# Two-level wavelet attention block with a spectral convolution on eight cores: another order at both ends of the unit loop

## Chip, cores and metric

The kernel runs on the 8 cores of one Trainium2 chip, two cores for each of 4 images. The cores don't talk to each other. The metric is the device time of the slowest core in microseconds (us), as the median of several executions. All data are 32-bit floats.

## What is computed

The input x is 4 images of 128 x 128 x 32 channels. Cut to what matters, the reference is:

```python
def _axial_mhsa(x, p):                  # 4 heads of 32
    for axis in (1, 2):                 # columns, then rows
        X = _layernorm(x, g, b)
        Q, K, V = (X @ wq + bq), (X @ wk + bk), (X @ wv + bv)
        A = softmax(Q K^T * KD ** -0.5) # along this axis
        x = (A V) @ wp + bp
    return x

for _ in range(2):                      # analysis: 128 -> 64 -> 32
    w = _dwt2(cur); hps.append(w[..., C:]); cur = w[..., :C]
cur = cur + 0.25 * _axial_mhsa(cur, lp)
for l in (1, 0):                        # synthesis
    mixed = einsum('gd,bhwdc->bhwgc', mix_w[l], hps[l])   # 3 bands
    hp_out = hps[l] + gain * _axial_mhsa(mixed, hp)
    cur = _idwt2([cur, hp_out])
# then along one image axis: moving average (trend), and per channel
# irfft(W[c] @ rfft(cur - trend)[:64]) + trend
```

## The kernel before, in words

**Units.** A core owns half an image. All attention is cut into 48 *units* (`STEPS` = 48), two (or in the later segments one) for each *pair* of chunks, and the units stand in seven segments: columns of the fine bands, of the coarse bands, then rows of the coarse and of the fine bands. The last 12 units (36 to 47) are rows of the fine bands 0, 1 and 2, four pairs each, and pair and unit go together there.

**One long software pipeline.** The order of each engine is written out by hand in a function `unit_step(n)`, called for n = -4 to 47. In step n the TensorE (PE) does `scores(n)`, `transposed_weights(n-2)`, `queries(n+1)`, the transposed tokens of the pair two units ahead, `outputs(n-3)` and `attended(n-2)`. VectorE (DVE) does `scores_less_max(n)` (the two operations `row_max` and `prob`) and `scale_heads(n-3)` (`recip`, `by_head`). ScalarE (ACT) copies between PSUM and SBUF (`q_t`, `z_t`, `prob_t` in two halves, `u_t`) and takes the exponential of `prob`. GpSimd (POOL) normalizes the tokens (`x_centered`, `x_square`, `z`, `values`) and sums the heads (`head_pairs`, `out_ring`). The SyncE queue (SP) stores `out_ring` and loads. An engine works strictly in this order, and each operation waits on semaphores for what it reads.

**The start.** While x arrives in four pieces, the weights are multiplied on PE, DVE makes the wavelet bands `high`, and `mixed_fine` band 0 piece by piece (`first_mixture`). The spectral work of the end is cut into 8 channel groups: `mode_dft_product(g)` (PE, 4 products into PSUM), `copy_mode_dft(g)` (ACT), `spectral_product(g)` (PE) and for groups 0 and 1 `copy_spectral(g)` (ACT). Groups 0 and 1 (`HEAD_GROUPS` = 2) are done at the start, the products of `mode_dft_product` in steps -4 and -2, so ahead of the first scores, and `scores(0)` waits for their copies since they lie in banks of `ps_score`.

**The end.** After step 47 come the rest of units 45 to 47, with the products of groups 2 and 3 between them, then for groups 2 to 7 spectral products (PE) and `add_trend` (DVE). Unit 47 is summed by DVE into `last_ring`, stored to `fine_out` in DRAM and loaded again in another layout (`load_attention`, into `x_rows`), since rows and columns change places. Only with this last load can `last_columns(k)` (DVE: `x_rows`, `row_sums`; POOL: `row_sums`), the 32 last products of PE (four rounds, L1421), and the copies and stores of the output follow. In the SP queue stores of a unit and the load of the unit before it take turns, and half of the last store is issued by ACT.

PSUM has 8 banks: `ps_score` 4, `ps_out` 2, `ps_pair` 2 (`ps_u`, `ps_q`).

## Time and profile before

| | |
|---|---|
| median of 3 runs | 285.31 us (285.29 to 286.31) |
| the profiled execution | 284.88 us |
| spans of the cores 0 to 7 in it | 277.1, 283.0, 275.8, 278.2, 282.7, 276.5, 276.7, 278.0 us |
| mean granted TensorE clock, cores 0 to 7 | 0.999, 0.968, 0.987, 0.990, 0.958, 0.999, 0.987, 1.000 |
| PE, DVE, ACT, POOL busy (core 4) | 91%, 78%, 67%, 51% of the span |
| DMA | 12.94 MB, mean 46 GB/s (core 4) |

A span is the time from the first to the last instruction of a core. The profiled execution is 1.88 us longer than its longest span (core 1), which is what lies around the program. Cores 1 and 4 are 4.5 us and more behind the other six. All cores run the same program on data of the same size.

### The profile page before, as it was taken

To read this page: it belongs to the slowest core of one execution; us is meant where nothing else is said; L and a number is where in the kernel's file an instruction comes from. 1 tells how busy PE (TensorE), PEld (TensorE's weight loads), DVE (VectorE), ACT (ScalarE), POOL (GpSimd) and SP (SyncE) were. 2 spreads that over 40 slices of the span, in tenths; PEclk is the share of its full clock that TensorE was granted. 3 is DMA by queue.
4 is the path that set the end of the run, shared out by engine and by line. 5 is a ranking of instruction groups with operands and counts; after the bars stand their busy time and mean duration, and the time that the engine had idled before them with its cause. 6 is when DMAs were issued, how large, how long until landed. Compare 5 with 4: busy or idle time off the path is not lost.

```text
span 282.7 us, 11440 instructions; the slowest of 8 cores (275.8 to 283.0 us)
## 1 busy us (share of the span) xinstructions
PE 257.9 (91%) x4680; PEld 225.5 (80%) x4680; DVE 221.0 (78%) x356; ACT 190.7 (67%) x408; POOL 145.1 (51%) x230
## 2 busy tenths in 40 slices
PE   0896979999998999999999999999999999989885
PEld 0785967877787887889898888879998888878874
DVE  2797856999996887696577878969687899994664
ACT  3852395788776677866776878877677878767221
POOL 5272452458363364675445454756666666623222
PEclk9997596999997999999999999999999999988999
DMA  6870000072101011101111122222212311122213
GB/s 147 204 153 2 0 5 2 0 152 39 21 12 21 8 16 21 17 12 16 21 23 22 44 52 40 47 48 45 47 49 44 84 31 30 31 51 57 36 33 148
DMA packets 36959, 12.94 MB, mean 46 GB/s; under 512 B 32075, under 2 KB 34635, under 8 KB 36908
## 3 DMA queue, kind: packets, MB, share of 16 engines
q1 hardware_dynamic: 36620, 12.19, 21.0%
q8 instruction: 37, 0.61, 0.9%
q14 instruction: 14, 0.11, 0.2%
q10 hardware_dynamic: 288, 0.03, 0.1%
HBM read 6.71 MB, written 4.19 MB: 39 GB/s over the span
## 4 chain that ended last, share of the span: by engine, by line
PE 55%; DVE 26%; ACT 7%; issue 5%; DMA 4%; SPq 2%; POOL 0%; ACTq 0%; POOLq 0%; DVEq 0%
PE ps_pair L1269 13%; PE ps_out L1358 12%; PE ps_score L1295 11%; PE ps_pair L1339 8%; DVE row_max L796 6%; DVE prob L800 5%; PE ps_out L1313 5%; DVE by_head L824 3%; DMA x_rows<-in_x 3%; PE ps_pair L1253 2%; PE ps_score L1421 2%; ACT prob L1085 1%; DVE mixed_fine L731 1%; ACT u_t L985 1%; DVE recip L819 1%
## 5 line engine op out<-in xcount | busy, mean ns | idle before, releaser
L796 DVE TENSOR_REDUCE row_max<-ps_score 128x16 f32<-128x1024 f32 (+1 forms) x48 | 52.2, 1087 | 19.8 <-PE ps_score L1295 19.4
L985 ACT ACTIVATE prob_t<-ps_out 128x512 f32<-128x512 f32 (+1 forms) x94 | 45.8, 540 | 29.2 <-PE ps_out L1313 29.1
L1295 PEld LDWEIGHTS ps_score<-z_t,q_t 32*128 32x128 f32 (+1 forms) x1664 | 48.5, 182 | 18.2 <-issue 17.0
L1269 PE MATMUL ps_pair<-z_t,w_score 128*128 128x128 f32 x384 | 58.8, 299 | 3.8 <-ACT u_t L985 2.8
L1295 PE MATMUL ps_score<-z_t,q_t 32*128 32x64 f32 (+2 forms) x1664 | 54.7, 272 | 3.3 <-ACT mode_dft L985 2.2
L1269 PEld LDWEIGHTS ps_pair<-z_t,w_score 128*128 128x128 f32 x384 | 49.5, 202 | 7.7 <-issue 5.1
L1358 PE MATMUL ps_out<-w_out,u_t 128*128 128x132 f32 x384 | 53.7, 285 | 1.6 <-ACT prob_t L985 0.8
L800 DVE TENSOR_TENSOR prob<-ps_score,row_max 128x1024 f32<-128x1024 f32 (+1 forms) x48 | 52.4, 1091 | 1.6
L1085 ACT ACTIVATE prob<-prob 128x1024 f32<-128x1024 f32 (+1 forms) x48 | 45.6, 950 | 10.4 <-DVE prob L800 10.2
L1358 PEld LDWEIGHTS ps_out<-w_out,u_t 128*128 128x128 f32 x384 | 49.2, 198 | 2.0 <-ACT u_t L985 1.0
L679 POOL TENSOR_TENSOR head_pairs<-by_head 128x256 f32<-128x256 f32 x47 | 37.4, 796 | 11.2 <-DVE by_head L824 11.2
L1339 PE MATMUL ps_pair<-prob_t,values 64*32 64x256 f32 (+3 forms) x1280 | 38.4, 302 | 2.8 <-ACT z_t L1070 1.5
L985 ACT ACTIVATE q_t<-ps_pair 128x512 f32<-128x512 f32 x48 | 28.7, 598 | 15.6 <-PE ps_pair L1269 15.4
L824 DVE TENSOR_TENSOR by_head<-ps_out,recip 128x512 f32<-128x512 f32 x48 | 33.2, 692 | 1.7
L985 ACT ACTIVATE u_t<-ps_pair 128x512 f32<-128x512 f32 x48 | 28.2, 588 | 7.5 <-PE ps_pair L1339 6.9
L1313 PE MATMUL ps_out<-wide_in,prob 64*128 64x64 f32 x656 | 31.2, 234 | 0.4
L638 POOL TENSOR_TENSOR values<-z,ones_column 128x256 f32<-128x256 f32 x32 | 19.8, 620 | 20.8 <-PE ps_pair L1339 20.7
L819 DVE RECIPROCAL recip<-ps_out 128x16 f32<-128x16 f32 x48 | 12.2, 254 | 22.7 <-PE ps_out L1358 22.4
L1339 PEld LDWEIGHTS ps_pair<-prob_t,values 64*32 64x32 f32 (+1 forms) x1280 | 20.9, 107 | 10.5 <-issue 7.9
L1313 PEld LDWEIGHTS ps_out<-wide_in,prob 64*128 64x128 f32 x656 | 24.8, 142 | 3.8 <-ACT prob L1085 1.2
L669 POOL TENSOR_TENSOR z<-x_centered,x_rstd 128x256 f32<-128x256 f32 x16 | 10.1, 629 | 30.5 <-ACT x_rstd L1124 30.5
L686 POOL TENSOR_TENSOR out_ring<-head_pairs 128x128 f32<-128x128 f32 x47 | 21.5, 457 | 5.6
(110 smaller groups left out, 288.3 us busy)
## 6 DMA issues: line engine op xcount, KB each, us to landing
x_rows<-in_x SPq DMA_DIRECT2D x8, 256.0 KB, 7.1
fine<-out_ring SPq DMA_DIRECT2D x48, 32.0 KB, 2.0
x_in<-fine SPq DMA_DIRECT2D x24, 64.0 KB, 2.6
out<-row_diffs SPq DMA_DIRECT2D x4, 256.0 KB, 2.2
x_rows<-fine_out SPq DMA_DIRECT2D x12, 64.0 KB, 2.5
fine_out<-out_ring SPq DMA_DIRECT2D x44, 16.0 KB, 1.7
coarse_rows<-low SPq DMA_DIRECT2D x4, 128.0 KB, 3.6
x_rows<-high SPq DMA_DIRECT2D x2, 256.0 KB, 3.9
```

The costliest lines, as they stand in the source:

```text
L679: nc.gpsimd.tensor_tensor(head_pairs[:, 0:span], heads[:, 0:span], heads[:, span:2 * span], ALU.add).then_inc(s_pairsum, 1)
L686: nc.gpsimd.tensor_tensor(to, lines(head_pairs[:, 0:PART]), lines(head_pairs[:, PART:span]), ALU.add).then_inc(s_outc, 1)
L796: nc.vector.tensor_reduce(most, src, AX.X, ALU.max).then_inc(s_max, 1)
L800: nc.vector.tensor_tensor(dst, src, wide, ALU.subtract).then_inc(s_sub, 1)
L824: nc.vector.tensor_tensor(by_head_bank, outs[:, :, :, 0:CH], by_bank.unsqueeze(3).to_broadcast([PART, 2, 2 * UNITS, CH]), ALU.mult).then_i ...
L985: copy = lambda out, src, scale=1.0: nc.scalar.activation(out, src, ACT.Copy, scale=scale)
L1085: nc.scalar.activation(part, part, ACT.Exp).then_inc(s_exp, 1)
L1269: last = mm(out, w_score[:, g.weights, head], tokens, start=True, stop=True)
L1295: last = mm(ps_score[rows, s, to:to + g.length], q_t[chans, u % 2, asking], z_t[chans, p % 2, keys], start=True, stop=True)
L1313: last = nc.tensor.transpose(ps_turned(u)[:, upper, HALF * k:HALF * (k + 1)], prob[rows, u % 2, PART * k:PART * (k + 1)], identity[rows, r ...
L1339: last = mm(to, values[keys, p % VALUES, CHUNK * cp + s], prob_t[keys, u % 2, asked], start=True, stop=True)
L1358: last = mm(ps_out[:, head // 2, HEAD_OUT * (head % 2):HEAD_OUT * (head % 2 + 1)], u_t[:, u % 2, PART * head:PART * (head + 1)], w_out[:, ...
```

## The change

Start of the loop:

- `mode_dft_product(0)` and `(1)` move from steps -4 and -2 to step 0, behind `queries(1)`, and into the two banks of `ps_out`. Their copies by ACT move to step 0 behind `q_t`. `scores(0)` no longer waits for them. `spectral_product` moves behind the transposed tokens, groups 0 and 1 now in steps 0 and 1 (before: 0 and 2).
- On DVE, `first_mixture(2)` moves from step -1 (ahead of `scores_less_max(0)`) to step 0 (behind it). Row sum, first level and mixture of piece 3 move from steps 0, 0, 1 to steps 1, 1, 2.
- The four copies into the first output weights `w_out` move from ACT (steps 1 and 2) to POOL (step 1).
- The first term of the mixture of band 1 was one ACT operation on 128x1024 in step 2. It becomes four on 128x256 in steps 2, 4, 6 and 8.

End:

- `mode_dft_product(2)` moves into step 47, into the unused halves of the banks of `ps_pair`, and its copy ahead of the last exponential. The products of group 3 come behind `outputs(47)`.
- The transposed weights of units 46 and 47 both go to the banks of `ps_score`, so 46 no longer waits for `ps_out`. Those of unit 46 are copied by DVE (one copy of 128x1024) instead of ACT.
- `attended(47)` goes to `ps_score[:, 2:4]` and comes directly behind `attended(46)`. `outputs(46)` goes to `ps_score[:, 0:2]`.
- All four parts of the last store are issued by ACT. In the SP queue the loads of the last four pairs (band 2) stand behind all stores.

```diff
-MODE_STEPS = {-4: 0, -2: 1}
-SPECTRAL_STEPS = {0: 0, 2: 1}
-FIRST_WEIGHT_STEPS = {1: (0, 1), 2: (2, 3)}
+MODE_STEPS = {0: (0, 1)}
+SPECTRAL_STEPS = {0: 0, 1: 1}
+FIRST_WEIGHT_STEP = 1
+PAIR_TERM_STEPS = {2: 0, 4: 1, 6: 2, 8: 3}
...
-        ps_turned = lambda u: ps_out if u < STEPS - 1 else ps_score
-        ps_mode = lambda g: ps_score[:, 2 + g % 2]
+        ps_turned = lambda u: ps_out if u < STEPS - 2 else ps_score[:, 0:2] if u == STEPS - 2 else ps_score[:, 2:4]
+        ps_attended = lambda u: ps_pair if u < STEPS - 1 else ps_score[:, 2:4]
+        ps_heads = lambda u: ps_score[:, 0:2] if u == STEPS - 2 else ps_out
+        ps_mode = lambda g: ps_out[:, g] if g < HEAD_GROUPS else ps_score[:, 2 + g % 2]
+        ps_spare = ps_pair[:, :, 2 * PART:4 * PART]
...
-                if p >= 1:
+                if 1 <= p < PAIRS - 3:
                     load_attention(p - 1)
-            load_attention(PAIRS - 1)
+
+            for p in range(PAIRS - 4, PAIRS):
+                load_attention(p)
...
+                if n == FIRST_WEIGHT_STEP:
+                    pool.wait_ge(s_wcenter, 1)
+                    pool.wait_ge(s_lastbands, 1)
+                    for part in range(UNITS):
+                        if part:
+                            pool.wait_ge(s_wfirst, part)
+                        rows, cols = slice(CH * part, CH * (part + 1)), slice(AUG * part, AUG * part + CH)
+                        nc.gpsimd.tensor_copy(w_out[rows, HIGH, :, cols], w_centered[rows, HIGH]).then_inc(s_wfirst, 1)
...
+            dve.wait_ge(s_u, STEPS - 3)
+            dve.wait_ge(s_pt, STEPS - 1)
+            turned = prob_t[:, (STEPS - 2) % 2].rearrange("p (k upper q) -> p upper k q", upper=2, q=HALF)
+            nc.vector.tensor_copy(turned, ps_turned(STEPS - 2).rearrange("p upper (k q) -> p upper k q", q=HALF)).then_inc(s_dveturn, 1)
...
-                    pe.wait_ge(s_mdftc, HEAD_GROUPS)
...
+                if u == STEPS - 3:
+                    pe.wait_ge(s_mdftc, HEAD_GROUPS + 1)
...
             for g in range(HEAD_GROUPS, GROUPS):
+                if g + 1 < GROUPS:
+                    mode_dft_product(g + 1)
                 spectral_product(g)
-                if g + 2 < GROUPS:
-                    mode_dft_product(g + 2)
```

PE's program at the start, before. L1226 is `mode_dft_product` (two groups), L1253 the transposed tokens, L1269 `queries`, L1240 and L1241 `spectral_product`, L1295 `scores`:

```order
L1216 MATMUL ps_out<-bp_part,ones_row 128x128
L1226 MATMUL ps_score<-matrices,mode_w 128x128 x8
L1253 MATMUL ps_pair<-wide_in,z 128x128 x2
L1269 MATMUL ps_pair<-z_t,w_score 128x128 x4
L1240 MATMUL ps_out<-matrices,wide_in 128x128
...
L1241 MATMUL ps_out<-matrices,mode_dft 128x128
L1295 MATMUL ps_score<-z_t,q_t 128x64 x16
```

The same place in the changed program, whose lines are others (L1248 for L1226, L1272 for L1253, L1288 for L1269, L1259 and L1260 for L1240 and L1241, L1313 for L1295):

```order
L1233 MATMUL ps_out<-bp_part,ones_row 128x128
L1272 MATMUL ps_pair<-wide_in,z 128x128 x2
L1288 MATMUL ps_pair<-z_t,w_score 128x128 x4
L1313 MATMUL ps_score<-z_t,q_t 128x64 x16
L1288 MATMUL ps_pair<-z_t,w_score 128x128 x4
L1248 MATMUL ps_out<-matrices,mode_w 128x128 x8
L1272 MATMUL ps_pair<-wide_in,z 128x128 x2
L1259 MATMUL ps_out<-matrices,wide_in 128x128
```

The first scores now stand ahead of the mode products and of the first spectral product, the second scores behind both.

VectorE around step 0 of the changed program (`row_max`, `prob` are the scores less their maximum, `mixed_fine` is `first_mixture(2)`, `w_centered` the centered output weights):

```order
L826 TENSOR_REDUCE x_var<-x_square 128x8
L810 TENSOR_REDUCE row_max<-ps_score 128x16
L814 TENSOR_TENSOR prob<-ps_score,row_max 128x1024
L744 TENSOR_SCALAR mixed_fine<-high,mix 128x256
L745 SCALAR_TENSOR_TENSOR mixed_fine<-high,mix,mixed_fine 128x256 x2
L819 TENSOR_REDUCE x_sum<-mixed_fine 128x8
L821 TENSOR_SCALAR x_shift<-x_sum 128x8
L850 TENSOR_REDUCE w_sum<-high_weights 128x4
L852 SCALAR_TENSOR_TENSOR w_centered<-w_sum,high_weights 128x128
L810 TENSOR_REDUCE row_max<-ps_score 128x16
```

Before, the two `mixed_fine` rows stood directly behind `x_var`, and `row_sums` and `high` of piece 3 between `x_shift` and `w_sum`.

PE's program at the end, before (L1313 transposed weights, L1358 `outputs`, L1339 `attended`), from the transposed weights of unit 46:

```order
L1313 MATMUL ps_out<-wide_in,prob 128x64 x16
L1313 MATMUL ps_score<-wide_in,prob 128x64 x16
L1226 MATMUL ps_score<-matrices,mode_w 128x128 x4
L1358 MATMUL ps_out<-w_out,u_t 128x132 x4
L1339 MATMUL ps_pair<-prob_t,values 32x4x32 x16
L1226 MATMUL ps_score<-matrices,mode_w 128x128 x4
L1358 MATMUL ps_out<-w_out,u_t 128x132 x4
L1339 MATMUL ps_pair<-prob_t,values 32x4x32 x16
L1358 MATMUL ps_out<-w_out,u_t 128x132 x4
L1241 MATMUL ps_pair<-matrices,mode_dft 128x128 x4
L1226 MATMUL ps_score<-matrices,mode_w 128x128 x4
```

And in the changed program (L1331 transposed weights, L1383 `outputs`, L1362 `attended`); the mode products of group 2 stand earlier there, in step 47:

```order
L1331 MATMUL ps_score<-wide_in,prob 128x64 x32
L1383 MATMUL ps_out<-w_out,u_t 128x132 x4
L1362 MATMUL ps_pair<-prob_t,values 32x4x32 x16
L1362 MATMUL ps_score<-prob_t,values 32x4x32 x16
L1383 MATMUL ps_score<-w_out,u_t 128x132 x4
L1383 MATMUL ps_out<-w_out,u_t 128x132 x4
L1248 MATMUL ps_score<-matrices,mode_w 128x128 x4
L1260 MATMUL ps_pair<-matrices,mode_dft 128x128 x4
```

Two groups of mode products no longer stand between the operations of the last three units.

## Rows read from the trace of the kernel before

**Rows 1.** All cores: span and mean granted TensorE clock.

```profile
core 1: 283.0 us, clock 0.968
core 3: 278.2 us, clock 0.990
```

**Rows 2.** Core 1, PE by stretches: length, busy, granted clock, DMA share, GB/s.

```profile
22.60:24.70 2.10, 0.33 (x3) 1.00 0.00 0
26.00:36.00 10.00, 9.74 (x70) 0.50 0.00 0
```

**Rows 3.** The page (core 4): granted clock in 40 slices, tenths.

```profile
PEclk9997596999997999999999999999999999988999
```

**Rows 4.** Core 1, PE in order of time: start, length, operation, [idle before].

```profile
24.76 1.12 PE L1295 MATMUL ps_score<-z_t,q_t 32*128 32x64 f32 x32 [1.83 <-ACT mode_dft L985]
```

**Rows 5.** Core 0, PE in order of time, at the start.

```profile
15.20 3.78 PE L1226 MATMUL ps_score<-matrices,mode_w 128*128 128x128 f32 x16
19.97 2.05 PE L1269 MATMUL ps_pair<-z_t,w_score 128*128 128x128 f32 x8 [0.57 <-ACT z_t L1070]
25.82 1.16 PE L1269 MATMUL ps_pair<-z_t,w_score 128*128 128x128 f32 x8
```

**Rows 6.** Core 0, DVE in order of time, units 0 to 4.

```profile
23.04 0.40 DVE L812 TENSOR_REDUCE x_var<-x_square 128x8 f32<-128x256 f32 x1
...
25.95 1.22 DVE L796 TENSOR_REDUCE row_max<-ps_score 128x16 f32<-128x1024 f32 x1 [0.96 <-PE ps_score L1295]
...
39.30 1.22 DVE L796 TENSOR_REDUCE row_max<-ps_score 128x16 f32<-128x1024 f32 x1 [1.43 <-PE ps_score L1295]
...
42.97 0.26 DVE L819 RECIPROCAL recip<-ps_out 128x16 f32<-128x16 f32 x1 [0.86 <-PE ps_out L1358]
...
45.03 1.21 DVE L796 TENSOR_REDUCE row_max<-ps_score 128x16 f32<-128x1024 f32 x1
```

**Rows 7.** Core 1, DVE: the row maximum of unit 4.

```profile
50.35 1.22 DVE L796 TENSOR_REDUCE row_max<-ps_score 128x16 f32<-128x1024 f32 x1 [0.30 <-PE ps_score L1295]
```

**Rows 8.** Core 0, ACT: second half of the first weights, band 1's first term.

```profile
38.46 0.64 ACT L985 ACTIVATE w_out<-w_centered 32x128 f32<-32x128 f32 x2
39.12 1.15 ACT L1051 ACTIVATE mixed_fine<-high,mix 128x1024 f32<-128x1024 f32 x1
```

**Rows 9.** Core 0, POOL: z of pair 0 and of pair 2.

```profile
15.82 0.82 POOL L669 TENSOR_TENSOR z<-x_centered,x_rstd 128x256 f32<-128x256 f32 x1 [3.28 <-ACT x_rstd L1124]
...
34.93 0.61 POOL L669 TENSOR_TENSOR z<-x_centered,x_rstd 128x256 f32<-128x256 f32 x1 [2.73 <-ACT x_rstd L1124]
```

**Rows 10.** Core 1, PE in order of time, at the end.

```profile
255.06 0.71 PE L1313 MATMUL ps_out<-wide_in,prob 64*128 64x64 f32 x16 [1.03 <-DVE by_head L824]
...
263.20 1.05 PE L1241 MATMUL ps_pair<-matrices,mode_dft 128*128 128x128 f32 x8
...
270.35 2.01 PE L1241 MATMUL ps_pair<-matrices,mode_dft 128*128 128x128 f32 x16
273.69 1.19 PE L1421 MATMUL ps_score<-spectral,row_sums 128*64 128x128 f32 x16 [1.33 <-POOL row_sums L715]
```

**Rows 11.** Core 1, DVE in order of time, at the end.

```profile
258.30 0.26 DVE L819 RECIPROCAL recip<-ps_out 128x16 f32<-128x16 f32 x1 [3.38 <-PE ps_out L1358]
...
264.88 0.29 DVE L962 TENSOR_TENSOR last_ring<-head_pairs 128x128 f32<-128x128 f32 x1
...
272.08 0.42 DVE L893 SCALAR_TENSOR_TENSOR x_rows<-x_rows 64x256 f32<-64x256 f32 x1 [1.73 <-DMA x_rows<-fine_out]
```

**Rows 12.** Core 1, the SP queue's DMA issues in order of time.

```profile
263.39 1.29 SPq L559 DMA_DIRECT2D x_rows<-fine_out  x1
264.73 1.83 SPq L533 DMA_DIRECT2D fine_out<-out_ring  x4
```

**Rows 13.** Core 1, the chain that ended last: start, length, what.

```profile
268.20 1.56 DMA fine_out<-last_ring
269.83 2.23 DMA x_rows<-fine_out
```

128 lines of the change are left out of this document (69 added, 59 removed).

## The prediction

> **What bounds the kernel now.** I read the spans of the cores first, since the slowest core is the metric. Core 1 needs 283.0 us, the slowest core of the other group, core 3, 278.2 [rows 1]. Core 4 is like core 1 (282.7 in the table). So 4.8 us of the time belong to two cores out of eight that run the same program, and the second view says why: PE by stretches shows core 1 busy for only 0.33 of 2.10 us (22.6 to 24.7), and after that stretch ten microseconds at 0.50 of the clock, 1.2 GHz for 2.4 [rows 2]. That idle stretch ends in `scores(0)`, which waited 1.83 us for ACT's copy `mode_dft` [rows 4]; ACT could only make that copy after the x_log of pair 1. Core 0 does the same step without a fall of the clock. The price is best read on DVE at one fixed place, the row maximum of unit 4: 45.03 on core 0, 50.35 on core 1 [rows 6, 7], 5.3 us. The span keeps nearly all of it.
>
> On a core without the fall, the third view (DVE in order of time) shows what is to be had at the start. After the variance of pair 1 (ends at 23.44) DVE waits 0.96, 1.43 and 0.86 us until unit 4, together 3.25 [rows 6]. Behind unit 4 DVE is nearly full for a long time and PE after it, so an earlier unit 4 moves everything behind it.
>
> The fourth view is the end of core 1. Three chains run side by side there. PE waits 1.03 us for `by_head` ahead of the transposed weights of unit 46 and goes from 255.06 to 263.20 through the last units, then does ten groups of four products until 272.36 (270.35 + 2.01), 0.92 us each [rows 10]. DVE ends `last_ring` at 265.17 [rows 11]. The last part of it is stored at 268.20 + 1.56, and the load takes 2.23 [rows 13], so DVE gets it at 272.08 [rows 11]. The first of the last products starts 1.61 us later, at 273.69 [rows 10]. The DMA chain ends last, PE's spectral chain is only 1.3 us behind it.
>
> **The start, step by step, on core 0.** PE's first matmuls run at half pace although the clock column says 1.00: the 16 of the mode products take 3.78 us, `queries` 2.05 on core 0 and later 1.16 [rows 5]; on core 1, 16 of the same size take 2.01 at the end [rows 10].
>
> Without the mode products, the tokens of pair 0 can be transposed when z is there, at 16.7 (15.82 + 0.82 [rows 9]) instead of 18.98 (15.20 + 3.78), so `queries(0)` starts 2.2 earlier than at 19.97. It runs from 17.8 to 19.9, and with 0.6 for ACT's copy `scores(0)` from 20.5 to 22.5 (1.12 times the same ratio), `queries(1)` to 24.4, all at half pace. So the scores are ready before DVE has the variance, and the wait of 0.96 goes. DVE then has 5.3 us of its own work (two operations of 1.22, first mixture 1.6, which is 25.95 - 0.96 - 23.44, and 1.3 that I take for four small ones) and could start the row maximum of unit 1 at 28.7. But PE now has the mode products in front of `scores(1)`: from 24.4, at 3.78 if the clock is still low, at 2.01 if it has risen; then tokens, the spectral group (two times 0.92) and the scores (1.12). They end at 29.6 to 31.3. **A new wait of 0.9 to 2.5 us** thus takes the place of the first one. The waits of 1.43 and 0.86 hang on ACT: it carried 0.64 and the same again for the weights, and 1.15 for band 1's first term, ahead of the copy that `queries(4)` waits for [rows 8]. Of these 2.4 us it keeps about 0.4, one quarter term. Both waits should go but for some 0.3. Gain on an undisturbed core: 3.25 - 0.3 - (0.9 to 2.5), so 0.5 to 2.1; I take 1.5, since the clock rose on most cores before the end of such a dense stretch.
>
> At nothing I cost: the four copies on POOL. No row shows such a copy; between 0.1 and 0.8 each it is at most 3.2 us, against a wait of 2.73 ahead of z of pair 2 [rows 9]. I take 2, hidden; at 3.2 plus the late `w_centered`, z of pair 2 and with it `attended(0)` are late by up to 1 us, which is inside the low end of the gain. The three quarter terms in steps 4 to 8 (0.4 each) lie on ACT, which isn't the bound there. DVE's first mixtures only change places.
>
> The Trainium skill (TensorE: Matmul & The Clock Gate, "What's actually happening") says that the slow clock is the default and activity releases it. The half pace of the first matmuls above agrees. It speaks against this change: 3.8 us of dense products leave the stretch ahead of the first scores. What that would do is the second rival below, worked out from the rows.
>
> **The end, step by step, on core 1.** (a) Transposing unit 46 into `ps_score` needs no `by_head`: -1.03. (b) Two groups of mode products leave the last units, -1.84; the first lies in step 47 in front of `outputs(44)`, where PE waits for ACT's `prob_t`. (c) `prob_t` of unit 46 on DVE: a row maximum over the same 1024 columns of PSUM takes 1.22 [rows 6]; between 0.7 and 1.5, I take 1.22. DVE was idle for 3.38 us before the next `recip` [rows 11], which pays for it; without that cover it would be 1.2 on the path. (d) `attended(47)` directly behind 46 saves a wait for `u_t`, but POOL's sums of units 45 and 46 and DVE's own `add_attention` (1.2) take turns with it; no gain. So `outputs(47)` ends about 2.9 earlier, at 260.3, and `last_ring` at 262.3 instead of 265.17.
>
> DMA chain: four issues by ACT at 1.83 for four [rows 12] until 264.1, 1.56 to land, 2.23 for the load [rows 13]: **268.0 instead of 272.06.** SP is done with its stores by then (two times 1.83 from about 260) and its loads stand ready; a long issue like the 1.29 [rows 12] costs 0.85 once. Before, SP was at unit 46's stores at 264.73 and thus late for the last one. PE chain: one group more to do than before (group 3's mode products), 260.3 + 11 x 0.92 = **270.4 instead of 272.36**. ACT's copy of group 4 comes behind its four issues, at 264.7, which is just when PE wants it. The last products need both: 268.0 + 1.61 = 269.6, and 270.4. So they start at 270.4 instead of 273.69: **gain 3.3**, bounded by 1.8 (only b works) and 4.1 (DMA chain alone).
>
> **Sum.** The largest span of a core without the fall is 278.2. 278.2 - 1.5 - 3.3 = 273.4. Around the span lie 1.88, and the median is 0.43 over the profiled execution's 284.88: 275.7. Core 4 shows one more slice at 0.7 of the clock, around 88 us [rows 3], worth up to 1.5; such a dip can hit any of eight cores, so I add 0.6. **276.3 us**, 3.2% less.
>
> The difference that counts is whether the fall of the clock in the start goes. For it: the idle stretch in front of it is filled, by `queries(1)` and the mode products, with no wait for ACT. After the clock rises PE has work back to back up to unit 2, and the later gap (unit 3) is the one that ACT's relief shortens.
>
> **Rivals.**
>
> 1. *The fall stays, at another place.* Six cores of eight did not fall with nearly the same gaps, so what falls depends on more than the program. PE's gap around `attended(0)` remains about 1 us. One core that loses its 4.8 is enough: 283.0 - 1.5 - 3.3 + 1.88 + 0.43 = 280.5. Chance 0.22.
> 2. *The clock rises late* (the skill's rule above). Mode products, tokens and the spectral group all at half pace: the new wait is 2.5 or more on the slowest core, gain at the start 0 to 0.5 instead of 1.5: 277.5. Chance 0.18.
> 3. *The end gives half.* ACT's queue (four issues in front of the mode copies) or long issues on SP hold the last load or the spectral groups by 1.7: 278.0. Against it: PE's chain has 0.8 us more than the DMA chain. Chance 0.10.
> 4. *Slower.* At half pace PE takes 1.8 times as long (2.05 to 1.16 [rows 5]); the 48 steps fill some 230 us, 4.8 each with PE 91% busy, so a step costs 3.4 more. If sparse PE work from 15.7 to 20.5 and no dense stretch kept the clock low into the fourth step, so three steps more than core 1 has today, it would be 280.5 + 3 x 3.4 = 290.7. From two steps more on (287.3) it is slower than before. Core 1 and the others rose within one dense stretch, so 0.03.
>
> The forecast itself has 0.45, and its own range is 274.5 to 277.2. The remaining 0.02 is for a gain larger than all of it.
>
> **Numbers.** Range 274.2 to 281.0: it holds the forecast, rivals 2 and 3, and most of rival 1. Under 0.5% (1.4 us) a measurement of this kernel hardly tells from no change. Faster 0.94, same 0.03 (rival 1 with an end that gives little), slower 0.03.
>
> **What the profile after would show.** Spans of the eight cores within 3 us and no 0.50 stretch before 60 us (clock term). DVE's row maximum of unit 0 without a wait, of unit 1 with one of 0.9 to 2.5, of unit 4 at about 43.5 on an undisturbed core (start). `last_ring` 2.8 us earlier against the last unit's row maximum, the last load landing before PE's last spectral group, and the first L1421-like product directly behind that group (end). I am wrong if a core still shows half clock for over 5 us in the start, if the row maximum of unit 3 still waits over 1 us, or if PE idles between its spectral groups and the last products.

## The result, and the profile after

The kernel after takes **277.82 us** (median of 6 runs, 276.19 to 280.11) against 285.43 before (285.29 to 286.31): ratio 0.9726, 95% interval 0.9672 to 0.9779. A second series, below, gave 277.10 (276.63 to 278.68), ratio 0.9737. Some executions show all cores of a die at a lower clock throughout; ratios, intervals and counts of runs here leave them out. The forecast was 276.3 with a range of 274.2 to 281.0. The profiled execution itself took 276.6, its slowest core 274.8.

The spans of all cores after. Rows 1 had 283.0 on core 1 and 278.2 on core 3:

```profile
core 0: 274.8 us, clock 0.996
core 1: 273.6 us, clock 0.997
core 2: 274.2 us, clock 0.992
core 3: 272.9 us, clock 0.998
core 4: 274.7 us, clock 0.991
core 5: 274.8 us, clock 0.992
core 6: 274.1 us, clock 1.000
core 7: 274.3 us, clock 0.996
```

The two late cores are gone. All eight lie within 1.9 us, and the page (core 5) has only one slice left at a lower clock, around 82 to 89 us; the falls in slices 4 to 7 of [rows 3] aren't there:

```profile
PEclk9999999999997999999999999999999999999999
```

PE by stretches on core 5 (length, busy, granted clock, DMA share, GB/s). The first two are the stretches of [rows 2]: 2.10 busy of 2.10 instead of 0.33, and full clock instead of 0.50. The third is the dip that remains:

```profile
22.60:24.70 2.10, 2.10 (x11) 1.00 0.03 8
26.00:36.00 10.00, 9.56 (x136) 1.00 0.00 1
82.00:86.00 4.00, 3.68 (x22) 0.61 0.13 17
```

PE in order of time at the start of core 5, to be held against [rows 4, 5]. Everything up to the mode products runs at half pace, and the clock rises within them (16 in 2.30, where half pace gave 3.78 and full pace 2.01):

```profile
17.55 2.05 PE L1288 MATMUL ps_pair<-z_t,w_score 128*128 128x128 f32 x8 [0.57 <-ACT z_t L1089]
20.33 1.98 PE L1313 MATMUL ps_score<-z_t,q_t 32*128 32x64 f32 x32 [0.73 <-issue]
22.25 2.08 PE L1288 MATMUL ps_pair<-z_t,w_score 128*128 128x128 f32 x8
24.11 2.30 PE L1248 MATMUL ps_out<-matrices,mode_w 128*128 128x128 f32 x16
...
28.35 1.12 PE L1313 MATMUL ps_score<-z_t,q_t 32*128 32x64 f32 x32
```

DVE on the same core: the row maxima of units 0, 1, 3 and 4, for [rows 6]. The first has no wait, the second has the new one, the third 0.23 instead of 1.43:

```profile
22.97 1.21 DVE L810 TENSOR_REDUCE row_max<-ps_score 128x16 f32<-128x1024 f32 x1
...
29.54 1.23 DVE L810 TENSOR_REDUCE row_max<-ps_score 128x16 f32<-128x1024 f32 x1 [1.25 <-PE ps_score L1313]
...
38.13 1.23 DVE L810 TENSOR_REDUCE row_max<-ps_score 128x16 f32<-128x1024 f32 x1 [0.23 <-PE ps_score L1313]
...
43.04 1.21 DVE L810 TENSOR_REDUCE row_max<-ps_score 128x16 f32<-128x1024 f32 x1
```

On the eight cores the wait before unit 1 is 1.14 to 1.26 (cores 2, 4, 5) or 1.98 to 2.29 (the other five), by whether the clock rose during or after the mode products; unit 4 starts at 42.28 to 44.20.

POOL's copies of the first output weights on core 5, with the operations around them ([rows 9] is before). Four take 1.33 us, and z of pair 2 still waits for ACT behind them:

```profile
30.35 1.33 POOL L705 COPY w_out<-w_centered 32x128 f32<-32x128 f32 x4
34.49 0.61 POOL L674 TENSOR_TENSOR z<-x_centered,x_rstd 128x256 f32<-128x256 f32 x1 [2.81 <-ACT x_rstd L1143]
```

The end of core 5 on PE, for [rows 10], and on DVE, for [rows 11]. The row maximum of unit 47 starts at 245.21 here and at 251.56 on core 1 before, so times are to be compared from there. The first product at 253.89 stands directly behind `outputs(47)`, as the one at 263.20 did before:

```profile
253.89 1.05 PE L1248 MATMUL ps_score<-matrices,mode_w 128*128 128x128 f32 x8
...
259.08 1.16 PE L1260 MATMUL ps_pair<-matrices,mode_dft 128*128 128x128 f32 x8 [0.56 <-ACT mode_dft L1007]
...
262.76 2.01 PE L1260 MATMUL ps_pair<-matrices,mode_dft 128*128 128x128 f32 x16
264.70 1.18 PE L1447 MATMUL ps_score<-spectral,row_sums 128*64 128x128 f32 x16
```

```profile
248.65 1.22 DVE L971 COPY prob_t<-ps_score 128x1024 f32<-128x1024 f32 x1
250.67 0.26 DVE L835 RECIPROCAL recip<-ps_out 128x16 f32<-128x16 f32 x1 [0.80 <-PE ps_out L1383]
...
256.14 0.29 DVE L984 TENSOR_TENSOR last_ring<-head_pairs 128x128 f32<-128x128 f32 x1
...
262.79 0.42 DVE L909 SCALAR_TENSOR_TENSOR x_rows<-x_rows 64x256 f32<-64x256 f32 x1
```

DVE's wait of 1.73 us for the DMA of `x_rows` is gone, and the last products start directly behind PE's last spectral group. What PE still loses there is the 0.56 us for ACT's copy of mode group 4.

One more thing went at the end, and the rows ahead of the prediction don't show it. Before, PE waits 0.84 us in step 47, ahead of `outputs(44)`, on every core, and on cores 2, 4 and 6 the clock falls once more there. Core 2 before, in order of time and as a stretch:

```profile
245.06 1.99 PE L1358 MATMUL ps_out<-w_out,u_t 128*128 128x132 f32 x8 [0.84 <-ACT prob_t L985]
```

```profile
245.50:248.50 3.00, 2.87 (x45) 0.50 0.55 123
```

In the changed program the products of mode group 2 fill that place (core 5):

```profile
245.04 1.16 PE L1248 MATMUL ps_pair<-matrices,mode_w 128*128 128x128 f32 x8
```

On the cores that fall there, `last_ring` starts 13.84 to 13.87 us after row maximum 47, on the other five 13.32 or 13.33. In the profiles of the five kernels with the old end (before, and experiments 1, 3, 4 and 5) 14 of 40 cores fall there, in those of the nine with the new end none of 72. No run changes this gap alone.

Cut at three fixed places, the slowest cores of both kernels compare so. For each: start of row maximum of unit 4; from there to that of unit 47; from there to the first of the last products; from there to the end of the span.

| core | unit 4 | to unit 47 | to the last products | to the end | span |
|---|---|---|---|---|---|
| before, core 1 (falls) | 50.35 | 201.21 | 22.13 | 9.31 | 283.0 |
| before, core 3 | 45.21 | 200.72 | 22.10 | 10.17 | 278.2 |
| after, core 5 | 43.04 | 202.17 | 19.49 | 10.10 | 274.8 |

### The profile page after: what moved, and what is told of

It is laid out like the page before. It is cut to its first block, busy times and chain, and to the rows that moved or that the text cites. A ratio compares the mean times of both kernels' runs of the same rounds, so it can differ in the third digit from the quotient of the medians.

```text
span 274.8 us, 11444 instructions; the slowest of 8 cores (272.9 to 274.8 us)
## 1 busy us (share of the span) xinstructions
PE 250.9 (91%) x4680; PEld 219.1 (80%) x4680; DVE 221.8 (81%) x357; ACT 189.2 (69%) x405; POOL 145.7 (53%) x234
## 4 chain that ended last, share of the span: by engine, by line
PE 54%; DVE 26%; ACT 7%; issue 6%; DMA 3%; SPq 1%; POOL 1%; ACTq 1%; DVEq 0%; POOLq 0%
PE ps_pair L1288 13%; PE ps_score L1313 10%; PE ps_out L1383 10%; PE ps_pair L1362 8%; DVE row_max L810 7%; DVE prob L814 6%; PE ps_out L1331 4%; DVE by_head L840 4%; DMA x_rows<-in_x 3%; PE ps_pair L1272 2%; PE ps_score L1447 2%; ACT prob L1104 1%; PE ps_pair L1260 1%; ACT u_t L1007 1%; DVE recip L835 1%
## 5 line engine op out<-in xcount | busy, mean ns | idle before, releaser
L1007 ACT ACTIVATE prob_t<-ps_out 128x512 f32<-128x512 f32 (+1 forms) x92 | 44.8, 539 | 27.4 <-PE ps_out L1331 27.3
L1288 PE MATMUL ps_pair<-z_t,w_score 128*128 128x128 f32 x384 | 57.5, 295 | 3.7 <-ACT u_t L1007 3.0
L1313 PEld LDWEIGHTS ps_score<-z_t,q_t 32*128 32x128 f32 (+1 forms) x1664 | 47.8, 180 | 15.9 <-issue 15.3
L1313 PE MATMUL ps_score<-z_t,q_t 32*128 32x64 f32 (+2 forms) x1664 | 54.0, 270 | 1.6 <-issue 0.7
L1288 PEld LDWEIGHTS ps_pair<-z_t,w_score 128*128 128x128 f32 x384 | 48.4, 198 | 7.8 <-issue 4.2
L1383 PE MATMUL ps_out<-w_out,u_t 128*128 128x132 f32 x376 | 51.1, 280 | 0.0
L1383 PEld LDWEIGHTS ps_out<-w_out,u_t 128*128 128x128 f32 x376 | 46.8, 193 | 0.1
L1362 PE MATMUL ps_pair<-prob_t,values 64*32 64x256 f32 (+3 forms) x1248 | 37.0, 297 | 2.0 <-ACT z_t L1089 0.7
L1007 ACT ACTIVATE q_t<-ps_pair 128x512 f32<-128x512 f32 x48 | 28.7, 598 | 10.4 <-PE ps_pair L1288 10.1
L1331 PE MATMUL ps_out<-wide_in,prob 64*128 64x64 f32 x640 | 29.7, 229 | 0.2
L1362 PEld LDWEIGHTS ps_pair<-prob_t,values 64*32 64x32 f32 (+1 forms) x1248 | 20.1, 105 | 9.5 <-issue 6.0
L1331 PEld LDWEIGHTS ps_out<-wide_in,prob 64*128 64x128 f32 x640 | 23.5, 138 | 3.1 <-ACT prob L1104 0.4
L657 POOL TENSOR_TENSOR x_centered<-mixed_fine,x_shift 128x256 f32<-128x256 f32 x12 | 8.1, 677 | 29.4 <-issue 19.7
```

The lines of the kernel that those rows point to most:

```text
L1007: copy = lambda out, src, scale=1.0: nc.scalar.activation(out, src, ACT.Copy, scale=scale)
L1288: last = mm(out, w_score[:, g.weights, head], tokens, start=True, stop=True)
L1313: last = mm(ps_score[rows, s, to:to + g.length], q_t[chans, u % 2, asking], z_t[chans, p % 2, keys], start=True, stop=True)
L1331: last = nc.tensor.transpose(ps_turned(u)[:, upper, HALF * k:HALF * (k + 1)], prob[rows, u % 2, PART * k:PART * (k + 1)], identity[rows, r ...
L1362: last = mm(to, values[keys, p % VALUES, CHUNK * cp + s], prob_t[keys, u % 2, asked], start=True, stop=True)
L1383: last = mm(ps_heads(u)[:, head // 2, HEAD_OUT * (head % 2):HEAD_OUT * (head % 2 + 1)], u_t[:, u % 2, PART * head:PART * (head + 1)], w_ou ...
```

## The experiments

Ratios are to runs of the kernel before on the same chip (285.0, 285.0 and 284.8 in the three series). Experiments 1, 2, 3 and 7 are one series, 4, 6, 8 and 9 the second, 5, 10, 11 and 12 the third. Each run has a clock for every core, so a count over all cores of all runs tells more than one profile. In the profiles every core with two falls in the start has a mean clock of 0.976 or less. The reverse need not hold: core 5 of experiment 5 has 0.979 with one fall in the start and two later ones. **85 of 272** core-runs of the kernel before are below 0.98.

**1. The start alone.** The kernel before with the mode products in step 0, the weights on POOL and band 1's term by pairs; the end as before.

```diff
-MODE_STEPS = {-4: 0, -2: 1}
+MODE_STEPS = {0: (0, 1)}
-FIRST_WEIGHT_STEPS = {1: (0, 1), 2: (2, 3)}
+FIRST_WEIGHT_STEP = 1
+PAIR_TERM_STEPS = {2: 0, 4: 1, 6: 2, 8: 3}
```

> The kernel before with the start of the change alone (mode groups 0 and 1 in step 0, first output weights on GpSimd, band 1's first term by pairs); the end stays as it was. If the fall of the clock on cores 1 and 4 came from the idle stretch ahead of the first scores, it is gone: slowest core 277 to 278.5 us, median about 279 (285.4 less 5 for the fall, less 0.8 to 1.5 for the start itself), no stretch of 0.50 before 60 us on any core, and a wait of 1 to 2.3 us before the row maximum of unit 1. If instead the fall of the clock comes whatever the start does, or only moves, the time stays above 283. The dip around 80 to 88 us may stay on some cores, 1.5 us each.

279.48 us (278.88 to 279.79), ratio 0.9807 (0.9772 to 0.9842). No core of 48 is below 0.98 (least: 0.986), and no core shows 0.50 before 60 us. As expected; only the wait before the row maximum of unit 1 reaches 2.67 us, where 1 to 2.3 was expected.

**2. The end alone.** The kernel before with units 46 and 47 in the score banks, `prob_t` of unit 46 on DVE, four stores on ACT and the loads behind them.

```diff
-        ps_turned = lambda u: ps_out if u < STEPS - 1 else ps_score
+        ps_turned = lambda u: ps_out if u < STEPS - 2 else ps_score[:, 0:2] if u == STEPS - 2 else ps_score[:, 2:4]
```

> The kernel before with the end of the change alone; the start stays as it was. My theory: cores 1 and 4 still lose 5 us to the clock behind their first scores and gain 2.6 at the end, so the slowest core is at 280.4 and the median at about 282.8; and start alone and end alone add up to the whole (285.4 to 277.8). Rival, that the two parts share a gain or that the end is worth the 3.3 us forecast: 282.1 or less, or a sum that misses the whole by over 0.7.

281.50 us (279.39 to 283.09), ratio 0.9885 (0.9827 to 0.9942). The falls stayed: cores 0 and 5 at 0.976 and 0.974, 9 of 32 below 0.98. The median is below the 282.8 expected and inside the rival's 282.1 or less, but the interval of the ratio holds both. From row maximum 47 to the last products the cores need 19.83 us in the mean, 19.87 after and 22.06 before, so no more than in the whole. The two parts multiply to 0.9694 and the whole has 0.9726 and 0.9737: together they promise some 1 us more than the whole gives, within the intervals. What no theory had expected is *where* the cores fell: core 0 not from 26 us as in [rows 2], but between 30.8 and 34.3, and again between 41.0 and 47.9. The second fall is no novelty. The kernel before has it too, on core 1 from 42.8 to 49.7 and on core 4 from 41.2 to 48.1, and the prediction didn't look there. Core 1 before, the same view as [rows 2]:

```profile
42.50:49.50 7.00, 6.11 (x64) 0.52 0.01 2
```

**3. One filler.** The prediction laid the fall to the idle stretch ahead of `scores(0)`. The kernel before, with that stretch filled:

```diff
+                if n == 0:
+                    for c in range(6):
+                        mm(ps_score[:, c // 4, PART * (c % 4):PART * (c % 4 + 1)], mode_w[:, c], dft, start=True, stop=True)
                 unit_step(n)
```

> The kernel before, with nothing of the change: only six useless products of 128 by 128 (mode weights by the dft matrix, written where the scores of unit 0 are written next) on TensorE between the first spectral products and the first scores, in the place where cores 1 and 4 stood idle for 1.8 us. They take 1.4 us at full pace. If that idle stretch is what brings the clock down, no core falls to 0.50 before 60 us and the cores come within 3 us of each other: slowest core 278 to 279.7 us, median 279.5 to 281.5, faster than before although the kernel does more. Rival (the fall has to do with the order of the other engines' work, with DMA, or with heat of the preceding work): cores 1 and 4 still at 0.50 from 26 us and the time 285 to 287.

285.65 us (285.20 to 287.88), ratio 1.0056 (1.0023 to 1.0089): not faster, rather **0.6% slower**, with 54 of 72 below 0.98. That the idle stretch ahead of `scores(0)` is the only one that matters is thus refuted. PE on core 5 by stretches (length, busy, clock, DMA share, GB/s) shows what takes its place:

```profile
29.60:31.00 1.40, 0.09 (x1) 1.00 0.00 0
32.50:35.50 3.00, 3.00 (x17) 0.50 0.00 0
39.90:41.30 1.40, 0.00 (x0) 1.00 0.00 0
42.50:48.50 6.00, 5.78 (x64) 0.51 0.00 0
```

Another idle stretch, another fall, twice. Five of the eight cores show this pair (0, 2, 4, 5 and 7), and all eight fall once more between 83 and 94 us, so that units 4 to 47 take 202.0 to 202.8 us where six cores before take 200.7 to 200.9; why all eight, stays open. The two rows of the same core that end those stretches:

```profile
31.08 1.12 PE L1295 MATMUL ps_score<-z_t,q_t 32*128 32x64 f32 x32 [1.39 <-DVE prob L800]
...
41.37 0.67 PE L1339 MATMUL ps_pair<-prob_t,values 64*32 64x256 f32 x16 [1.48 <-ACT z_t L1070]
```

The gap of 1.38 or 1.39 ahead of `scores(1)` is there on cores 0, 2, 3, 5, 6 and 7 before as well, without a fall in that execution, so it doesn't decide alone. But on every core of the traces that fell in the start, a gap of 1.38 to 2.21 ends 0.3 to 2.1 us ahead of the first fall, and one of 1.48 or 1.49 stands ahead of every second fall. On cores 1 and 4 before, the first of them is the gap ahead of `scores(0)`, as the prediction had it (1.83 and 2.21); ahead of `scores(1)` these two waited only 0.26. In the kernel after no gap from 18 to 60 us is longer than 0.75.

**4. Both long gaps filled.** The kernel of experiment 3, and five products more in the gap ahead of `scores(1)`:

```diff
+                if n == 1:
+                    for c in range(5):
+                        mm(ps_out[:, 1, PART * (c % 4):PART * (c % 4 + 1)], mode_w[:, c], dft, start=True, stop=True)
```

> The kernel before, with useless products of 128 by 128 in both long gaps of TensorE's start: six between the first spectral products and scores of unit 0 (as in the run with one filler) and five ahead of scores of unit 1, where every core stood idle for 1.4 us. The run with the first filler alone had 1.39 us idle ahead of scores of unit 1 on all eight cores, and five of them fell to 0.50 behind it and a second time behind a gap of 1.48. If any gap of some 1.4 us in the start can bring the clock down and the change gained its 5 us by closing that one too, no core falls between 20 and 60 us here, no clock is below 0.985, and the median is 280 to 281.5 us (285.0 less 5 for the fall, and up to 1.4 for a filler on cores whose clock rises late). Rival (idle time has nothing to do with it; the order of work on the other engines has): falls on five of eight cores again and 285 or more.

**The falls in the start are gone**: none of 88 core-runs below 0.98, and in the profile no core is under full clock from 22 to 60 us, though not one line of the change is in it. Core 5, the same view as above:

```profile
22.00:50.00 28.00, 24.78 (x419) 1.00 0.01 3
```

The time was 283.04 us (281.20 to 284.75), ratio 0.9940 (0.9904 to 0.9976): 1.7 us faster, less than the 3.5 to 5 expected. The profile shows both reasons. The fillers delay cores whose clock rises late (unit 4 at 45.8 to 46.6 on cores 0, 2 and 3, where [rows 6] has 45.03). And four of eight cores fell once at 84 to 89 us, cores 4 and 5 again at 248 in the gap of the old end, core 2 again at 222:

```profile
222.00:228.00 6.00, 6.00 (x100) 0.73 0.20 36
```

Its way from unit 4 to unit 47 took 204.77 us, 200.7 without falls.

**5. ACT's relief alone.** The kernel before with the weights on POOL, the term by pairs and the later mixtures; the mode products stay where they were.

```diff
-BAND_MIX_STEPS = {1: 2, 2: 17}
+BAND_MIX_STEPS = {2: 17}
-FIRST_MIX_STEPS = {-3: 1, -1: 2, 1: 3}
+FIRST_MIX_STEPS = {-3: 1, 0: 2, 2: 3}
```

> The kernel before with only that part of the start that takes work off ScalarE: first output weights copied by GpSimd, band 1's first term by pairs, the later row sums and mixtures; the mode products stay ahead of the first tokens. Both kernels' rows say what this part is worth: row maximum of unit 1 to that of unit 4 is 14.17 us before and 13.50 after, so row maximum of unit 0 to unit 4 should be 18.4 us here on cores without a fall (19.08 before). The gaps ahead of scores of units 0 and 1 (1.3 to 2.2 and 1.39 us) stay, so some cores still fall to 0.50 in the start, and the median is only 0 to 1 us below before. Rival, that the relief of ScalarE is what removed the falls: no core below 0.985 and 279 to 280.

280.96 us (279.09 to 281.81), ratio 0.9859 (0.9804 to 0.9913), **3.8 us faster**: between the two theories, and far more than mine allowed. Only 2 of 48 core-runs are below 0.98. Three cores in the profile (3, 4 and 5) did fall behind their gap of 1.38, but only once in the start. Core 3:

```profile
27.23 1.12 PE L1300 MATMUL ps_score<-z_t,q_t 32*128 32x64 f32 x32 [1.38 <-DVE prob L810]
28.28 1.51 PE L1274 MATMUL ps_pair<-z_t,w_score 128*128 128x128 f32 x8
...
36.85 0.67 PE L1344 MATMUL ps_pair<-prob_t,values 64*32 64x256 f32 x16 [0.75 <-ACT z_t L1076]
```

```profile
29.00:32.00 3.00, 3.00 (x16) 0.50 0.00 0
36.00:50.00 14.00, 13.18 (x243) 1.00 0.01 4
```

From row maximum 0 to 4 these three cores need 18.94 or 18.95 us, the five without a fall 18.58 or 18.59. **With ScalarE relieved, one fall of 3.5 us costs 0.4 us, and no second one follows.** In the old queue it costs more, and the second fall adds to it. In experiment 3, where the first fall is as long, core 5 reaches `attended(0)` 12.92 us after row maximum 0 and core 3, without a fall, after 11.59: 1.3 us for the first fall. At row maximum 4 it is 22.23 against 19.09, so 1.8 more with the second. On core 1 before, whose first fall is 10.4 us long, the two parts are 3.15 (14.72 against 11.57 on core 0) and 2.2.

What lies between, as far as the rows show, is ACT's queue. In the kernel before, the copies of the weights run just ahead of `prob_t`, `q_t` and the `z_t` for which `attended(0)` waits, and the whole band term (1.15) runs ahead of the next `u_t`. Core 1 before:

```profile
37.90 0.63 ACT L985 ACTIVATE w_out<-w_centered 32x128 f32<-32x128 f32 x2
```

There the gap ahead of `attended(0)` is 1.48 or 1.49, 0.98 on cores without a first fall. With the shorter queue it is 0.75 behind a fall, and the chain breaks. So of the 5.5 us of experiment 1, 3.8 come from this part, as far as two series can be compared. The moved mode products, which leave no gap ahead of `scores(1)`, bring the rest by difference; no run has them alone. This part also holds DVE's later mixtures, and no run separates them from ACT's relief.

**6. The early group.** The kernel after with mode group 0 back ahead of the first tokens.

```diff
-MODE_STEPS = {0: (0, 1)}
+MODE_STEPS = {0: (1,)}
+                if n == -4:
+                    pe.wait_ge(s_matrix, 16)
+                    mode_dft_product(0)
```

> The kernel after, with mode group 0's products back in the idle time ahead of the first tokens, as before the change, and only group 1 in step 0. The first tokens then start 0.8 us later (the four products at half pace end at 17.1 and not by 16.3); the wait of DVE before the row maximum of unit 1 (1.1 to 2.3 us) shrinks by the 1.15 us of one group, or 1.9 at half pace; the clock rises earlier. If that new wait is what kept the start from giving more, row maximum of unit 4 comes 0 to 1 us earlier than the 42.3 to 44.2 of the kernel after and the time is 0 to 1 us less. Rival: TensorE then has a gap ahead of scores of unit 1 again, some cores fall to 0.50 behind it, and the time is 279 or more.

277.59 us (276.64 to 279.84), ratio 0.9756 (0.9712 to 0.9799): no difference. Unit 4 starts at 43.19 to 43.84, and DVE still waits about as long ahead of unit 1, 1.03 to 2.16 on the eight cores. PE on core 0 shows why:

```profile
20.80 1.98 PE L1316 MATMUL ps_score<-z_t,q_t 32*128 32x64 f32 x32 [0.69 <-ACT q_t L1007]
22.71 2.08 PE L1291 MATMUL ps_pair<-z_t,w_score 128*128 128x128 f32 x8
24.58 1.92 PE L1249 MATMUL ps_out<-matrices,mode_w 128*128 128x128 f32 x8
```

`scores(0)` starts 1.0 us later than after in the mean of the cores (20.96 and 19.98), and the clock rises later too: the first product at full pace behind the mode products starts at 26.4 to 27.9 us on the eight cores, 25.5 to 27.4 after. Half of the work was taken out of the place ahead of `scores(1)`, and what stayed runs at the slow rate. My idea that the new wait was the reserve of the start fell. The Trainium skill (TensorE: Matmul & The Clock Gate, "What's actually happening") says that activity releases the slow clock; the trace agrees in that PE runs at half pace through its first products on every core of both kernels. Yet the four products of a group more ahead of the tokens (2.08 us at half pace) didn't bring the rise forward here; with those of both groups there, in the kernel before, `queries(0)` ran at full pace on six cores of eight.

**7. Fillers at the dip.** The kernel after with two useless products ahead of `attended(9)` and three ahead of the transposed weights of unit 10, against PE's gaps of 0.55 and 0.78 at 79 to 82 us.

```diff
+                if u == FILL_UNIT:
+                    fill(ps_u[:, 0:PART], 2)
```

> The kernel after, with two useless products ahead of the attended values of unit 9 and three ahead of the transposed weights of unit 10, in the two gaps of TensorE (0.55 us for the exponentials' sums, 0.78 us for ScalarE's u_t) behind which three of eight cores fell to 0.50 at 82 to 86 us. Each filler is shorter than its gap, so without the clock it costs nothing. If the gaps bring the fall, no core shows 0.50 between 80 and 92 us, all clocks are 0.995 or more and the time is 0.5 to 1.5 us below the 277.8 of the kernel after, with less spread between runs. Rival (the fall there has another cause, or the remaining gap is enough): clocks of 0.991 on some cores again and 277 to 279.

No core of the profile is below full clock from 18 to 110 us, and 4 of 40 core-runs are below 0.9935, against 22 of 96 for the kernel after. But the time is 277.8 (276.30 to 278.57), ratio 0.9742 (0.9702 to 0.9783): the same. The dips went and the gain didn't come. In the profiles of experiments 7, 11 and 12, which have these fillers, none of 24 cores dips between 80 and 90 us; in the five of the new kernel without them (after, 6, 8, 9 and 10) 8 of 40 do. One dip costs its core 1.5 to 2.0 us (from unit 4 to 47: 202.17 to 202.68 on the three cores after, 200.7 on the others); unit 4 starts up to 2.5 us apart from core to core, so the core with a dip is often not the last.

**8. The kernel after again**, beside 9 and 6.

> The kernel after once more, unchanged, as the measure for the two beside it: 276.2 to 280.1, median about 277.8.

277.10 us, ratio 0.9737 (0.9708 to 0.9765).

**9. ACT's stores parted by a copy.** The kernel after with:

```diff
-            store_last(act)
-            for g in range(HEAD_GROUPS + 2, GROUPS):
+            store_last(act, (0, 1))
+            copy_mode_dft(HEAD_GROUPS + 2)
+            store_last(act, (2, 3))
+            for g in range(HEAD_GROUPS + 3, GROUPS):
```

> The kernel after, with ScalarE's queue at the end in another order: two of the four stores of the last tokens, then the copy of mode group 4, then the other two. The prediction held that this copy, behind all four issues, comes just when TensorE wants it; the trace shows 0.56 us of waiting on core 5 and 1.53 on core 1. If that wait is on the path, the spectral products of group 4 start without a wait, first last-product to row maximum of unit 47 goes from 19.5 to 20.6 down to about 18.9, and the time falls by 0.5 to 1 us (the two stores issued 0.6 us later still land, with the loads behind them, before they are needed). Rival (the loads behind the stores then end last, DVE waits for x_rows again): no change, or 0.5 slower.

276.33 us (275.65 to 277.11), ratio 0.9700 (0.9677 to 0.9723), 0.8 below its neighbour, with intervals that overlap. In the profile only four cores lost PE's wait (0, 1, 6 and 7). Two issues took 0.91 to 1.09 us on these, 1.87 to 2.31 on the other four. ACT's queue on cores 0 and 4, then:

```profile
255.29 0.95 ACTq L441 DMA_DIRECT2D fine_out<-last_ring  x2
```

```profile
255.54 2.31 ACTq L441 DMA_DIRECT2D fine_out<-last_ring  x2
```

From row maximum 47 to the last products the four take 18.93 to 19.39 us, the other four 19.89 to 20.35. The mean of all is 19.64, and 19.65 in experiment 8, so the profile doesn't show the 0.8 us. On the four faster cores the granted clock reads 0.81 from 258 to 262 us on, which no core of the kernel after shows; whether that takes back a part of the gain stays open.

**10. The loads as before.** The kernel after with two last stores on SP and each load behind its pair's store.

```diff
-                if 1 <= p < PAIRS - 3:
+                if p >= 1:
                     load_attention(p - 1)
-            for p in range(PAIRS - 4, PAIRS):
-                load_attention(p)
+            load_attention(PAIRS - 1)
```

> The kernel after with the DMA work of the end as before: two of the four last stores on SP, two on ScalarE, and each load of the last band right behind its pair's store instead of all four behind the loop. If the order of the loads is worth something by itself, the first last-products wait for the row sums again (DVE for x_rows, 1 to 1.7 us), and the time is 278 to 279, about 1 us above the kernel after (277.1 to 277.8). Rival: the reordered work of TensorE alone brings the whole gain at the end, and ScalarE with two issues instead of four lets mode group 4's copy through in time: 276.3 to 277.8, not slower than after.

277.58 us (276.83 to 278.44), ratio 0.9744 (0.9699 to 0.9789): not slower by what this measurement can tell. Yet DVE waits for the DMA of `x_rows` on all eight cores, 1.1 to 2.6 us, as it did in [rows 11]:

```profile
265.33 0.42 DVE L910 SCALAR_TENSOR_TENSOR x_rows<-x_rows 64x256 f32<-64x256 f32 x1 [2.61 <-DMA x_rows<-fine_out]
```

From row maximum 47 to the last products the cores need 20.8 us on average, 19.65 in experiment 8. The order of the loads thus does what it is for, and 1.1 us of it were seen in the profiled execution. That the median shows none of it stays open; the profiled execution is the slowest of its six (278.44), that of experiment 8 the fastest of its six (276.63).

**11. Fillers and stores behind the copy.** Experiment 7 together with `copy_mode_dft(HEAD_GROUPS + 2)` ahead of all four stores of ACT.

> The kernel after with the two fillers at units 9 and 10, and at the end mode group 4's copy ahead of all four of ScalarE's stores. With stores of 1.9 to 2.3 us between copies 4 and 5, both copies should be in time, where half of the cores still waited 0.6 to 1.0 us when two stores stood ahead. The next wait is that for GpSimd's row sums, 0.2 to 0.6 us. Expected 275 to 276.3 us, no clock below 0.99. If the stores are then late for the loads, DVE waits for x_rows and the time is 277 or more.

**275.62 us** (275.32 to 276.27), ratio 0.9677 (0.9634 to 0.9720): the lowest median of all, 1.5 us below the kernel after in experiment 8 (1.7 by the ratios 0.9677 and 0.9737), with little spread. The two are from different series, and the intervals of their ratios overlap slightly. PE's wait for the copy of group 4 is gone on seven cores. On core 2 PE has no wait left and the last products follow row maximum 47 after 18.66 us. On six others the wait is now for POOL's row sums, behind the DMA, 0.38 to 1.68 us, and the mean is 19.59, hardly less than in experiment 8. Core 5 was the slowest, 21.40, with two causes. `last_ring` starts 12.38 us after row maximum 47 instead of 10.93, as POOL's `out_ring` waited for an earlier store:

```profile
254.94 0.45 POOL L692 TENSOR_TENSOR out_ring<-head_pairs 128x128 f32<-128x128 f32 x1 [1.59 <-DMA fine_out<-out_ring]
```

The other 1.3 us lie behind `last_ring`, where ACT's four stores take 2.37 us to issue and SP's loads twice as long as on core 2. SP's four loads on core 2 and on core 5:

```profile
257.28 1.85 SPq L565 DMA_DIRECT2D x_rows<-fine_out  x4
```

```profile
257.71 3.96 SPq L565 DMA_DIRECT2D x_rows<-fine_out  x4
```

**12. The same with the early group.**

> The kernel of the run with fillers and the later stores, and mode group 0's products ahead of the first tokens as in the run with the early group. That run had no clock below 0.994 on any core in its undisturbed runs, and a row maximum of unit 4 at 43.2 to 43.8 us on all cores, against 42.3 to 44.3 after, so the slowest core should be earlier by some 0.5 us: 274.8 to 276.3, at least as fast as its neighbour.

276.73 us (275.97 to 277.83), ratio 0.9713 (0.9668 to 0.9759): not faster than its neighbour, rather 1 us slower (the intervals overlap). The early group brings nothing in company either.

## Why the prediction held, and where its steps missed

**The fall of the clock.** That it would go was the likeliest case, and it went: 0 of 416 core-runs below 0.98 in the nine kernels that have the new start, 85 of 272 before. The price (5 us on the slowest core) was read rightly, unit 4 at 50.35 and not 45, but it is that of two falls and not of one. The cause was told wrongly in one step. The prediction laid all of it to the idle stretch ahead of `scores(0)`; filling that one brought nothing (experiment 3). Either that gap or the one ahead of `scores(1)` can start it, the latter alone on five cores, and the gap ahead of `attended(0)`, which grows when PE is late, brings the second fall (experiments 3 to 5). Rival 1 leant on six cores that "did not fall with nearly the same gaps". Ahead of `scores(0)` these six waited 0, 0, 0.16, 0.31, 0.34 and 1.28 us, and the two that fell 1.83 and 2.21. The prediction did name "work back to back up to unit 2", which is what closes the gap ahead of `scores(1)`, and in its last sentence the later gap that ACT's relief shortens. It gave neither a price, and the second one is the larger part: relief alone gave 3.8 us. That no fall was left in the start is therefore in part luck: the argument covered one gap of three.

**The new wait of 0.9 to 2.5 us.** Seen as 1.14 to 2.29. The size was taken too low, 1.45 where the mean of the eight is 1.78: five cores are at the late end. Rival 2 (the clock rises late) is half true. After, `queries(0)`, `scores(0)` and `queries(1)` run at half pace on all eight cores (2.05, 1.98 or 1.99, and 2.08 us), and the rise comes within or behind the mode products. Before, with those products ahead of the tokens, `queries(0)` was at full pace on six cores already, and `scores(0)` on seven. Core 1 before:

```profile
20.01 1.13 PE L1269 MATMUL ps_pair<-z_t,w_score 128*128 128x128 f32 x8 [0.56 <-ACT z_t L1070]
```

This also tells the cores apart. The two with `queries(0)` at half pace (0 and 7) didn't wait ahead of `scores(0)` at all; of the six on which PE was fast by then, two waited 1.83 and 2.21 us and fell. The start was to give 1.5. The mean start of unit 4 over the cores without a fall was 44.65 before; after it is 43.19 and, in experiment 8, 43.62: gains of 1.5 and 1.0. The two mode groups, which the prediction had at 2.01 to 3.78 us, took 2.20 to 3.35 on the eight cores.

**POOL's copies hidden.** Right: 1.33 us for four (2 taken), and z of pair 2 still waits 2.81 for ACT behind them.

**The end.** PE is through the last units 8.68 us after row maximum 47 (253.89 - 245.21), before 11.64 (263.20 - 251.56): 2.96 earlier, 2.9 predicted. DVE's copy takes 1.22, as taken from the row maximum, and 0.80 of its idle time is left. `last_ring` comes 10.93 after the row maximum instead of 13.32: 2.39, predicted 2.8. The DMA chain no longer ends last. The step that missed is the copy of mode group 4 "just when PE wants it": PE waited 0.54 to 0.73 us on five cores and 1.32 to 1.71 on three. The copy stands behind the four issues, and these stand behind `last_ring`, which came 0.4 us later than predicted; the issues took 1.84 to 2.03 us on the five cores and 2.62 to 3.02 on the three, where 1.83 had been set. So the gain is 2.64 on core 5 (22.13 - 19.49) and 2.2 in the mean of eight cores (22.06 - 19.87), where **3.3** was predicted. Experiment 9 took the wait away on four cores, experiment 11 on seven, but other waits took its place. A term that the prediction didn't have is the fall at step 47 of the kernel before, 0.5 us of `last_ring` on three cores, though not on core 1, from which the end was reckoned. Its reading of [rows 3], one more slice at a lower clock, leaves out the two at 0.8 near the end.

**The sum.** Predicted slowest span: 273.4 + 0.6 for a dip = 274.0; it was 274.8, with a dip of 1.45 in it on core 5 (202.17 - 200.72), so the smaller gain at the end and the larger dip were in part made good by unit 4, which came 2.17 earlier between the two slowest cores and not 1.5. From the slowest core without a fall: 278.2 - 2.17 (unit 4) + 1.45 - 2.61 - 0.07 = 274.8. The profiled execution was 276.6, near the forecast; the median of 12 runs in two series is 277.2. The 0.43 set between a profiled execution and the median was 0.5 to 1.2: with no core far behind the others, the time is the largest of eight, and a late load, a late rise or a dip on any core can set it. That this makes up the excess is argued, not shown by a run.

**Rivals.** The fall at another place (rival 1) happened in experiment 3 and not in the start of the changed kernel. The rest was in play by parts: some late rise, some loss in ACT's queue. Nothing spoke for rival 4.

## What to carry to other kernels

Look for the clock on every core, not on the slowest one, and list PE's idle gaps ahead of each fall: the slowest of eight cores sets the time, so a gap that is harmless on six is still worth closing. Ask of a gap what it does to the next one; here a shorter queue (ACT's), which absorbs a small delay, broke the chain to better effect than filling PE with work (3.8 us gained against 1.7). And a filler is only an experiment: it showed the cause and brought about a third of what reordering real work did (1.7 of 5.5 us).

## What the runs showed of the hardware

- A fall of the clock begins up to 2.2 us after a gap of PE has ended: the gap ahead of `scores(1)` ended at 31.1 and the clock was at 0.50 from 32.4 (experiment 3, core 5), while on core 2 before it fell at 245.1, where the gap of 0.84 ended. Gaps of 1.38 or 1.39 us ahead of `scores(1)` were followed by a fall on some cores and not on others of the same execution, the gap of 0.84 on three of eight (before), gaps of about 0.5 and 0.78 close together, ahead of 82 us, on three of eight (after) and one of eight (experiment 8).
- A granted clock of 0.81 appears too, near the end: before on cores 2, 3 and 6 from 264 to 268 us on, in experiment 9 on four cores from 258 to 262 us on.
- Issuing DMAs has a long tail: two issues of the same stores take 0.91 to 1.09 us or 1.87 to 2.31, four loads 1.85 or 3.96. On ACT's queue, which also copies for PE, PE's wait was 1 us longer by it on three cores after (four issues 2.62 to 3.02 us instead of 1.84 to 2.03).
- A PSUM copy of 128 by 1024 on DVE takes 1.22 us, as a row maximum over the same columns does; a copy of 32 by 128 between SBUF tiles on POOL takes 0.33 (1.33 for four), on ACT 0.32 (0.64 for two [rows 8]).
